# Relation passes of a graph network: sums kept in f32, three PSUM banks for gathers, one-hot tiles loaded a block ahead

### Which function is being tuned?

```python
h = relu(layernorm(x));  x += attention_layer(h)        # softmax over the edges of a node
h = relu(layernorm(x));  x += count_layer(h)            # plain sums over edges, scaled by degree
h = relu(layernorm(x));  x += weight_layer(h)           # sums with edge_weight
h = relu(layernorm(x));  x += relations(h)              # two convolutions, the subject here

def _rgcn_conv(x, src, dst, edge_type, inv_deg, basis, comp, root, bias):
    xs = x[src]
    c = comp[edge_type]                                 # 8 relations, 4 bases
    m = sum(c[:, b:b + 1] * (xs @ basis[b]) for b in range(4))
    agg = jax.ops.segment_sum(m * inv_deg[:, None], dst, num_segments=n_nodes)
    return agg + x @ root + bias
# inv_deg = 1 / (number of edges of this type into this node); relations = conv2(relu(conv1(h)))
```

### What was edited?

The scaled sums `Zs` stay in f32: four f32 transposes of two relations each replace the sixteen bf16 ones, one f32 copy takes them out, and four f32 matmuls against a new f32 weight tile `Wpair` replace the 24 bf16 ones of the eight relations. The window's own rows (the ninth block, for `root`) stay in bf16 parts. The splitting of the sums on ScalarE, VectorE and GpSimd goes. Pairs of gathered columns use PSUM banks 0, 1 and 6 in the order of `PAIR_BANK`; bank 6 is left out from pair 12 to 21, while it holds the turned sums. The six blocks of one-hot matrices get a buffer and a semaphore each, so a block's load waits only for that block's gathers of the window before.

```diff
+PAIR_BANK = (0, 1, 6, 0, 1, 6, 0, 1, 6, 0, 1, 6, 0, 1, 0, 1, 0, 1, 0, 1, 0, 1, 6, 0, 1)
+NP = CPW // 2
+assert len(PAIR_BANK) == NP
+TURNED = min(q for q in range((CPW + GS[0]) // 4, NP) if PAIR_BANK[q] == 6)
+
+
+def pairs_to_wait(q):
+
+    return max(p for p in range(q - NP, q) if PAIR_BANK[p % NP] == PAIR_BANK[q]) + 1
...
-        rOT = [cv.take(GS[0] * P, bf16) for _ in range(3)]
+        rOT = [cv.take(GS[g] * P, bf16) for g in range(NG)]
...
-        Zr = cv.take(RELS * DIM).rearrange("p (r c) -> p r c", r=RELS)
-        Zp = cv.take((RELS + 1) * RW, bf16).rearrange("p (r c) -> p r c", r=RELS + 1)
-        ZT = cv.take((RELS + 1) * 2 * P, bf16).rearrange("p (r b n) -> p r b n", r=RELS + 1, b=2)
+        Zh = cv.take(RW, bf16)
+        ZT = cv.take(RELS // 2 * P).rearrange("p (j n) -> p j n", n=P)
+        ZTh = cv.take(2 * P, bf16).rearrange("p (b n) -> p b n", b=2)
...
-                        elif g >= 3:
-                            sp.wait_ge(r_gath, dx * (CPW // 2) + (o * WINDOWS * (CPW // 2) + G0[g - 2] // 2))
                         elif not first:
-                            sp.wait_ge(r_gath, dx * (CPW // 2) + (o * WINDOWS * (CPW // 2)
-                                                                  + (G0[g + 3] + GS[g + 3] - CPW) // 2))
-                        to = (w_OT if order == 1 else rOT)[g % 3]
-                        sp.dma_start(to[:, 0:GS[g] * P], hots_of(dx, g)).then_inc(f_hot[g % 3], 16)
+                            sp.wait_ge(r_gath, dx * (CPW // 2) + (o * WINDOWS * (CPW // 2) + (G0[g] + GS[g] - CPW) // 2))
+                        to = w_OT[g % 3] if order == 1 else rOT[g]
+                        sp.dma_start(to[:, 0:GS[g] * P], hots_of(dx, g)).then_inc(f_hot[g], 16)
...
-                    with pool.Fori(0, WINDOWS) as d:
-                        pool.wait_ge(z_mid, d + (n - 3) * WINDOWS + 1)
-                        pool.tensor_tensor(Zp[:, 0:RELS, 0:DIM], Zr, Zp[:, 0:RELS, 2 * DIM:3 * DIM],
-                                           ALU.subtract).then_inc(z_low, 1)
...
-                                           ps[q % 2][:, 0:2 * RW].rearrange("p (k c) -> p k c", k=2), ACT.Copy).then_inc(r_ev, 1)
-
-                    def high_of_sums(dx):
+                                           ps[PAIR_BANK[q]][:, 0:2 * RW].rearrange("p (k c) -> p k c", k=2), ACT.Copy).then_inc(r_ev, 1)
+
+                    def own_rows(dx):
+
                         act.wait_ge(z_s, dx + (o * WINDOWS + 1))
-                        act.activation(Zp[:, RELS, :], Hp[:, bass.ds(dx, 1), 0:RW].rearrange("p w c -> p (w c)"), ACT.Copy)
-                        act.activation(Zp[:, 0:RELS, DIM:2 * DIM], Zs, ACT.Copy).then_inc(z_hi, 1)
-
-                    def middle_of_sums(dx):
-                        act.wait_ge(z_rest, dx + (o * WINDOWS + 1))
-                        act.activation(Zp[:, 0:RELS, 2 * DIM:3 * DIM], Zr, ACT.Copy).then_inc(z_mid, 1)
+                        act.activation(Zh, Hp[:, bass.ds(dx, 1), 0:RW].rearrange("p w c -> p (w c)"),
+                                       ACT.Copy).then_inc(z_hi, 1)
 
                     def turned_sums(dx, b):
-                        act.wait_ge(z_t, dx * 3 + (o * WINDOWS * 3 + b + 1))
-                        m = 1 if b == 2 else 4
-                        act.activation(ZT[:, 4 * b:4 * b + m, :, :].rearrange("p r b n -> p (r b n)"),
-                                       psb[6 + b % 2][:, 0:m * 2 * P], ACT.Copy).then_inc(z_tc, 1)
+                        act.wait_ge(z_t, dx * 2 + (o * WINDOWS * 2 + b + 1))
+                        if b == 0:
+                            act.activation(ZT.rearrange("p j n -> p (j n)"), ps[6][:, :], ACT.Copy).then_inc(z_tc, 1)
+                        else:
+                            act.activation(ZTh.rearrange("p b n -> p (b n)"), psb[7][:, 0:2 * P], ACT.Copy).then_inc(z_tc, 1)
...
-                                    high_of_sums(dx - 1)
-                                if g == 1:
-                                    middle_of_sums(dx - 1)
+                                    own_rows(dx - 1)
                                 if g == 3:
                                     turned_sums(dx - 1, 0)
                                     turned_sums(dx - 1, 1)
-                                if g == 4:
-                                    turned_sums(dx - 1, 2)
...
-                        if not (is_zero(dx) and q < 2 and o == 0):
-                            pe.wait_ge(r_ev, dx * (CPW // 2) + o * WINDOWS * (CPW // 2) + (q if q == 0 else q - 1))
+                        if not (is_zero(dx) and pairs_to_wait(q) < 1 and o == 0):
+                            pe.wait_ge(r_ev, dx * NP + (o * WINDOWS * NP + pairs_to_wait(q)))
+                        if q == TURNED and not (is_zero(dx) and o == 0):
+                            pe.wait_ge(z_tc, dx * 2 + (o * WINDOWS * 2 - 1))
                         for k in (2 * i, 2 * i + 1):
                             c = G0[g] + k
                             rhs = Hp[:, c, 0:RW] if c < WINDOWS else \
                                 Hp[:, bass.ds(dx, 1), 0:RW].rearrange("p w c -> p (w c)")
-                            last = pe.matmul(ps[q % 2][:, (k % 2) * RW:(k % 2 + 1) * RW],
-                                             rOT[g % 3][:, k * P:(k + 1) * P], rhs, start=True, stop=True)
+                            last = pe.matmul(ps[PAIR_BANK[q]][:, (k % 2) * RW:(k % 2 + 1) * RW],
+                                             rOT[g][:, k * P:(k + 1) * P], rhs, start=True, stop=True)
                         last.then_inc(r_gath, 1)
...
-                        zs = dx * 3 + o * WINDOWS * 3
+
                         if b == 0:
-                            pe.wait_ge(z_low, dx + (o * WINDOWS + 1))
-                        if b == 1:
+                            pe.wait_ge(z_s, dx + (o * WINDOWS + 1))
+                            for j in range(RELS // 2):
+                                last = pe.transpose(ps[6][:, j * P:(j + 1) * P],
+                                                    Zs[:, 2 * j:2 * j + 2, :].rearrange("p r c -> p (r c)"), ident[:, :])
+                        else:
+                            pe.wait_ge(z_hi, dx + (o * WINDOWS + 1))
                             pe.wait_ge(z_done, dx + (o * WINDOWS + 1))
-                        if b == 2:
-                            pe.wait_ge(z_tc, zs + 1)
-                        for r in range(4 * b, min(4 * b + 4, RELS + 1)):
                             for half in range(2):
-                                to = (2 * (r % 4) + half) * P
-                                last = pe.transpose(psb[6 + b % 2][:, to:to + P],
-                                                    Zp[:, r, (1 - half) * DIM:(3 - half) * DIM], identb[:, :])
+                                last = pe.transpose(psb[7][:, half * P:(half + 1) * P],
+                                                    Zh[:, (1 - half) * DIM:(3 - half) * DIM], identb[:, :])
                         last.then_inc(z_t, 1)
 
                     def transform(dx):
-                        pe.wait_ge(z_tc, dx * 3 + (o * WINDOWS * 3 + 3))
-                        for r in range(RELS + 1):
-                            for a in range(PARTS):
-                                last = pe.matmul(ps[7][:, 0:DIM], ZT[:, r, a // 2, :],
-                                                 Wparts[:, a, WSTART[3 + o] + r * DIM:WSTART[3 + o] + (r + 1) * DIM],
-                                                 start=(r == 0 and a == 0), stop=(r == RELS and a == PARTS - 1))
+                        pe.wait_ge(z_tc, dx * 2 + (o * WINDOWS * 2 + 2))
+                        for a in range(PARTS):
+                            pe.matmul(ps[7][:, 0:DIM], ZTh[:, a // 2, :],
+                                      Wparts[:, a, WSTART[3 + o] + RELS * DIM:WSTART[3 + o] + (RELS + 1) * DIM],
+                                      start=(a == 0), stop=False)
+                        for j in range(RELS // 2):
+                            last = pe.matmul(ps[7][:, 0:DIM], ZT[:, j, :], Wpair[:, o, j, :], start=False,
+                                             stop=(j == RELS // 2 - 1))
                         last.then_inc(z_out, 1)
...
-                                if g == 4:
-                                    turned_sums(dx - 1, 2)
 
                     gathered(0, 0)
                     relate(0, True, False)
                     with act.Fori(1, LASTW) as d:
                         relate(d, False, False)
                     relate(LASTW, False, True)
-                    high_of_sums(LASTW)
-                    middle_of_sums(LASTW)
-                    for b in range(3):
+                    own_rows(LASTW)
+                    for b in range(2):
                         turned_sums(LASTW, b)
                 if n == 3:
                     parts_of_h(6)
@@ -1139,7 +1139,7 @@
                     if g == 0:
                         pe.wait_ge(f_tab, dx + 1)
                 else:
```

(31 more changed lines are left out.)

### What did one profiled run look like?

How to read it: one execution, slowest core, us unless ns; L and a number is a source line. 1 busy time by engine, 2 the same in 40 slices (tenths; PEclk the granted TensorE clock), 3 DMA queues, 4 the chain that set the end, 5 groups by cost and what they waited for, 6 DMA issues and landing times.

```text
span 5917.4 us, 248557 instructions
## 1 busy us (share of the span) xinstructions
PE 4783.7 (81%) x93647; PEld 3944.7 (67%) x93647; DVE 4563.0 (77%) x10291; ACT 3312.4 (56%) x9407; POOL 1096.9 (19%) x1785
## 2 busy tenths in 40 slices
PE   2566666665699999958886999969999997999997
PEld 1334343433699999957775999956666665666665
DVE  8999999998766666678998999976666665666665
ACT  3566666654233333337774333357777776777776
POOL 2455555554000000000001222210000000000000
PEclk7777777777899999989998999989999998999999
DMA  1000000000577777730002444423333332323332
GB/s 44 1 1 1 1 1 1 1 1 14 166 230 224 226 228 224 228 117 1 0 0 64 118 118 120 119 66 83 85 83 84 85 83 78 83 83 85 83 85 74
DMA packets 305215, 501.28 MB, mean 85 GB/s; under 512 B 76918, under 2 KB 78454, under 8 KB 305126
## 3 DMA queue, kind: packets, MB, share of 16 engines
q1 hardware_dynamic: 303782, 499.39, 28.9%
q0 software_dynamic: 576, 0.52, 0.1%
q10 hardware_dynamic: 768, 0.16, 0.0%
HBM read 408.40 MB, written 91.57 MB: 84 GB/s over the span
## 4 chain that ended last, share of the span: by engine, by line
issue 41%; DVE 29%; PE 25%; DVEq 2%; DMA 1%; ACT 1%; POOL 1%; POOLq 0%; ACTq 0%; SPq 0%
PE PS L1170 9%; DVE agg L1686 7%; DVE arena L1650 6%; PE PS L1152 4%; PE PS L1156 4%; DVE Hp L1650 3%; DVE arena L1692 2%; DVE tmp L1650 2%; PE PS L1210 2%; PE PS L1224 1%; PE PS L1242 1%; DVE arena L2126 1%; DVE arena L2134 1%; PE PS L1284 1%; PE PS L1298 1%
## 5 line engine op out<-in xcount | busy, mean ns | idle before, releaser
L1650 DVE TENSOR_TENSOR arena<-iotab,arena 128x1024 bf16<-128x1024 bf16 (+6 forms) x1813 | 1685.7, 959 | 531.2 <-PE PS L1364 477.3
L925 ACT ACTIVATE arena<-PS 128x384 bf16<-128x384 f32 x2450 | 1077.1, 492 | 520.4 <-PE PS L1357 507.4
L1364 PE MATMUL PS<-arena 32*128 32x193 bf16 (+1 forms) x41552 | 1080.6, 243 | 1.2 <-ACT arena L925 1.2
L764 ACT ACTIVATE arena<-PS,m 128x196 bf16<-128x196 f32 x1813 | 743.9, 429 | 547.2 <-POOLq L535 328.2
L1364 PEld LDWEIGHTS PS<-arena 32*128 32x128 bf16 x41552 | 815.6, 93 | 180.4 <-issue 140.3
L1357 PE MATMUL PS<-Hp,arena 128*128 128x192 bf16 (+1 forms) x4900 | 662.2, 250 | 113.6 <-DMA arena<-hots 58.6
L1038 PE MATMUL PS<-arena,tmp 128*128 128x262 bf16 x1813 | 507.2, 328 | 291.4 <-DVE tmp L1650 291.3
L1030 PE MATMUL PS<-agg,onesb 128*128 128x196 bf16 x1715 | 515.8, 302 | 203.7 <-ACT arena L764 200.7
L1170 PE MATMUL PS<-arena 128*128 128x68 f32 x4900 | 603.4, 277 | 0.0
L1031 PE MATMUL PS<-Hp,own_b 128*128 128x196 bf16 x1813 | 547.0, 305 | 54.9 <-DVE Hp L1650 53.6
L1170 PEld LDWEIGHTS PS<-arena 128*128 128x128 f32 x4900 | 570.9, 192 | 0.0
(11 more groups left out here) (360 smaller groups left out, 8233.7 us busy)
## 6 DMA issues: line engine op xcount, KB each, us to landing
arena<-hots SPq DMA_DIRECT2D x735, 256.0 KB, 2.7
arena<-codes SPq DMA_DIRECT2D x245, 512.0 KB
hots<-arena SPq DMA_DIRECT2D x245, 256.0 KB, 4.5
arena<-hots SPq DMA_DIRECT2D x147, 320.0 KB, 2.9
arena<-codes SPq DMA_DIRECT2D x49, 640.0 KB
hots<-arena SPq DMA_DIRECT2D x49, 320.0 KB, 4.5
rows_h<-Hn SPq DMA_DIRECT2D x4, 1568.0 KB, 9.1
rows_l<-Y SPq DMA_DIRECT2D x1, 1764.0 KB, 10.4
```

The costliest lines, as they stand in the source:

```text
L764: act.activation(junk[:, j % 4, :], ps[j % 4][:, 0:KEYS], ACT.Relu, bias=m256[:, 0:1], accum_out=rank[:, j:j + 1]).then_inc(k_rank, 1)
L925: act.activation(RG[g % 2][:, 2 * i:2 * i + 2, 0:RW], ps[q % 2][:, 0:2 * RW].rearrange("p (k c) -> p k c", k=2), ACT.Copy).then_inc(r_ev, 1)
L1364: last = pe.matmul(ps[2 + q][:, b * SW:b * SW + SW - o], one_hot[32 * q:32 * q + 32, b * P:(b + 1) * P], rows_of[32 * q:32 * q + 32, 0:SW ...
L1650: return dve.tensor_tensor(to.rearrange("p k (n t) -> p k n t", t=4), iota_of[:, 0:n].rearrange("p (n t) -> p n t", t=4)[:, None, :, :] .t ...
```

### How fast was the old version?

| what | us |
|---|---|
| median of 3 runs | 5921.53 |
| the profiled execution | 5919.13 |
| span of that profile | 5917.4 |
| TensorE busy, whole span | 4783.7 (81%) |
| VectorE busy, whole span | 4563.0 (77%) |
| ScalarE busy, whole span | 3312.4 (56%) |
| first and last gather of the relation passes | 3939.0 and 5888.3 |
| stretch 4400 to 4800 of them: TensorE, VectorE, ScalarE, GpSimd busy | 369.37, 258.59, 293.12, 34.72 |
| granted clock in that stretch | 1.00 |
| DMA in that stretch | 30% busy, 84 GB/s |

### What was predicted before the run?

TensorE's own work and few stalls were taken as the bound; per window 1.3 us saved, less 0.2 turns and 0.5 new wait, net 0.6: 59 us over 98, plus 10 at pass ends, less about 1 for copies: 5853 us (5815 to 5888).

### What happened to the run time?

New time over old: 0.9759, so faster.

The changed kernel takes 5778.82 us (4 runs, 5777.77 to 5779.56) against 5921.75 us for the kernel before (4 runs): a ratio of 0.9759, interval 0.9742 to 0.9776, so 143 us less. The forecast was 5853 us, in a range of 5815 to 5888: the direction held, the gain was twice the forecast.

A forecast was written before the change was run, and what follows sets the result against it.

The forecast's parts named there:

- The ends of the passes: Serial drain from scaled sums to last output, 8.6 us, becomes about 4 us without the splits: 10 us in all.
- TensorE bounds the window, the splits are beside it: Relation-pass windows of 19.5 us, TensorE busy 92%: removing ScalarE's splits and the GpSimd and VectorE subtractions alone gains nothing.
- The stall belongs to the ninth block: Before the ninth turned block TensorE sits 1.16 us; this, its turns and late gathers go: 1.3 us per window.
- the forecast's account: Rival when dropping the ninth block: its 1.0 us wait and turns go, about 1.1 us per window, 5815 us or less.
- An f32 turn of 128 columns costs 0.23 us: TensorE's turns, scaled from 0.123 us for 68 columns: four plus two bf16 take 1.04 against 0.85 us, +0.2 us.
- strongest way to slower: f32 turns and products not overlapping weight loads: eight cost 3.8 instead of 1.4 us, near 6050 us; slower given 0.04.
- The transform gets shorter: Multiplication by relation weights: shorter but brings nothing, since the next scatters wait for four reductions of 1.94 us anyway.
- The third bank, for which the forecast had only a cost: First gather reusing bank 6 waits behind ScalarE's evictions and one 512-column copy; TensorE stalls about 0.5 us per window.
- Six one-hot buffers bring nothing: One-hot loads in the relation passes: no gather in the steady stretch waits for a load, so no gain.
- The two weight copies cost 1 us: Two added weight copies early in the kernel cost about 1 us.
- The second pass was taken to be as the first: Both relation passes: one window time of 19.5 us and one net gain of 0.6 us for all 98 windows.

### Why the direction was right and the size wrong

**The main cause.** The kernel gained 143 us, from 5921.75 to 5778.82 us. With the f32 sums alone (two banks, three buffers) it took 5798.22 us, so 123 us of it is theirs. The largest share is that ScalarE copies the turned sums out in 0.89 us a window instead of 1.95 us (and a third copy of 0.39 us later). These copies stand between two evictions in ScalarE's order, and with two banks TensorE can run only two pairs of gathers ahead of the evictions. Adding two unused copies to the kernel with the f32 sums alone, so that ScalarE's copy-outs take nearly as long as before (1.86 us), brought it back to 5893.89 us: 96 us for 0.97 us more of copying in each of 98 windows. The second share is TensorE's shorter turn, 0.31 us a window in the traces, about 30 us. The ends of the passes give 9 us. Against these stands, with two banks, a restart (from the transform to the next window's first scatter) that is slower by 0.24 us a window in the first pass. The third bank repairs that and brings the other 20 us.

**TensorE bounds the window, the splits are beside it: right.** With the two copies of ScalarE and the subtractions of VectorE and GpSimd put back into tiles that nothing reads, the kernel took 5780.01 us, 1.2 us more than the changed one, and its windows were no longer. The old wait of the turns for GpSimd's result cost nothing in a window either: from the first scatter to the turns it is 6.67 us before and after.

**The stall belongs to the ninth block: wrong, though its size came out, by luck.** The ninth block is the window's own rows, turned after the eight relations' sums. The forecast took TensorE's 1.16 us of idle time ahead of it as that block's price, put what goes with the block at 1.3 us, and added a new wait of 0.5 us for the third bank: 0.8 us less, where the trace shows 0.89 us. Both terms were too large, and their errors offset each other: with two banks that part of the window fell by 1.06 us, and the third bank took back 0.17 us. And the kernel before without any ninth block took 5909.81 us: 12 us less in all and 2.3 us in the first pass, not the 1.1 us a window that the forecast's account gives; TensorE then waited 1.01 us at the next gather, for an eviction behind the same two copies. The releaser named in the profile, a copy of ScalarE, was right; which consumer waits for it was of no weight. So with copies as long as before, taking the wait away would have brought almost nothing.

**An f32 turn of 128 columns costs 0.23 us: wrong, and the step that failed most.** It was scaled from an f32 product of 68 columns. Four f32 turns with two bf16 ones took 0.60 us, not 1.04 us, and were 0.31 us shorter than the sixteen of before (0.91 us), where 0.2 us longer was forecast: 0.5 us of the 0.65 us a window by which the first pass beat the forecast. Done twice, the four turns added 41 us, 0.105 us each. An f32 turn is one record; an f32 product is two (eight records for the four of the transform), as the other pass's 4900 records for its 2450 products could have told. The forecast took one record's pace, 0.123 us, for a whole product. Its 1.4 us for four turns and four products together came out (four times 0.105 us, and 0.92 us for the products: 1.34 us) only because the turns were priced at twice their cost and the products at half of theirs; the turns are on the path, and in the changed kernel the products are not, as the next paragraph shows. The Trainium skill, page "TensorE: Matmul & The Clock Gate", section "Terms", says that a load or product on trn2 has a transpose mode that is four times faster for FP32. The traces agree: 0.105 us for 128 turned columns against 0.92 us for four products of 64 columns, which is 4.4 times less for a column. The forecast's strongest way to slower (f32 turns and products that don't overlap their loads) did not show: those eight took 1.34 us, not 3.8 us. Its own figures, 2.4 us in each of 98 windows more, end near 6090 us and not 6050 us.

**The transform gets shorter: wrong.** The forecast held the new transform to be shorter, and that without effect. From its first record to the next gather it went from 0.79 us (27 bf16 matmuls) to 1.01 us (three bf16 and four f32 products). In two banks this delayed the next scatters, 2.68 us after the transform's start instead of 2.44 us before. With three banks it is 2.39 us, where VectorE's four reductions end.

**The third bank, for which the forecast had only a cost: wrong.** It does make one gather wait (0.46 us of idle weight loads, 0.17 us a window net), but it saves 0.29 us at the restart. With two banks the changed kernel took 5799.26 us, so the bank brings 20 us: 4.8 us in the first pass and 10.0 us in the second, the rest where a pass starts.

**Six one-hot buffers bring nothing: right.** With three and six of them, in two banks, the kernel took 5798.22 and 5799.26 us.

**The ends of the passes: right.** From the last scaling of the sums to the last output it was 9.28 us in both passes, by starts; after, 4.97 and 4.51 us: 9 us together, against 10 forecast. At the first of them the turns begin 0.75 us after the scaling begins instead of 4.28 us, since the splits no longer stand between.

**The two weight copies cost 1 us: too low, if it was they.** The first gather of the relation passes starts 3.8 us later than before (3942.8 against 3939.0 us). In the other five kernels that have these copies it starts at 3940.3 to 3943.1 us, and in the one other that has not at 3939.3 us. So it comes 1 to 4 us later wherever the copies are, but no kernel differs from another in them alone. In the changed kernel the first window regains 2.4 us of it.

**The second pass was taken to be as the first: wrong.** There the window fell by 1.51 us, not 1.26 us. Of the 0.25 us more, 0.14 us is a gap ahead of the old transform that is gone (0.76 us from the start of the last scatters to the transform, 0.62 us in pass 1) and that no wait in the profile explains, and 0.1 us a restart that got faster there, from 2.43 to 2.28 us; the reductions of that pass have no count to read first, and with two banks the gathers' waits for evictions hide that, as far as the traces show. The gap lies between the first weight load of the transform, which starts on time (0.61 us after the scatters' start), and its first product, 0.15 us later. It is also gone in the kernel before without its ninth block (0.61 us to the first product). Why it is there stays open; over 48 windows it is 7 us.

### What carries over to other kernels?

A long instruction on an engine that also evicts PSUM was priced here by what stands behind it in that engine's order, not by who is recorded waiting for it: removing the named waiter moved the stall to the next one (12 us gained), shortening the copies removed it (96 us came back with the long copies). Before scaling a cost from a group's pace, count the group's records against the operations in the code, and don't take a product's price for a turn. Work taken off engines that had slack was worth nothing in the steady windows and showed only where the chain is serial, at the ends (9 us).

### What was not expected of the hardware?

- f32 turns of 128x128: 0.105 us each at a granted clock of 1.00, less than half of an f32 product of 64 columns (two records, 0.92 us for four of them).
- In the changed kernel the same four f32 turns, after some 3 us without matmuls, were recorded over 1.11 us at the end of the first pass and over 0.66 us at the end of the second. The granted clock was 0.50 from 4842.2 to 4843.3 us and 1.00 from 5758.4 to 5759.2 us: it had fallen to the lower of its two levels (1.2 GHz) before the one and not yet before the other. These 0.45 us are nearly all by which the two drains differ (4.97 and 4.51 us).
